# Cross-attention with an expert layer on one Trainium2 core: projections gathered into the even slots of a head pair, the weighing of values into the odd ones

## Chip, cores, metric

The kernel runs on one core of one Trainium2 chip. The metric is device time in microseconds, lower is better; the result is given against the kernel before, run on the same chip.

## What is computed

The reference, cut to what matters here (sizes: x is 2 x 512 x 256, the context 2 x 1024 x 256, 16 heads of 64):

```python
xn = layer_norm(x);  lat = layer_norm(xn, lat_g, lat_b);  ctx = layer_norm(ctx_1024, ctx_g, ctx_b)
q = heads(lat @ Wq);  k, v = split(heads(ctx @ Wkv))
k = concat([k1 * cos - k2 * sin, k2 * cos + k1 * sin])        # rotary, halves k1, k2 of each head
attn = softmax(clip(q @ k.T / 8, -11, 11))
x = x + (attn @ v) @ Wo + bo
# expert layer: each token goes to its best of 8 experts, at most 128 tokens each
gate, expert = top1(softmax(layer_norm(x) @ wg))
x = x + gate * (layer_norm(x) @ W[expert].T + b[expert])
```

## The kernel before

The program is written out by hand for each engine, with semaphores between them; nothing is scheduled by a planner. All large operands are split into a high and a low part in the `fp32r` type (`q_hi`, `q_lo` and so on), and a product is made of three matmuls: high by high, high by low, low by high.

The attention is done in 16 units (`UNITS`), one for each pair of heads and batch entry. A unit `u` has eight chunks of 128 keys, and a chunk is numbered `c = 8u + j`. The loop over a unit has four slots (`jj` 0 to 3) of two chunks. What TensorE (PE) does in it:

- `score(c)`: the scores of one chunk, for two heads at once, each head on 64 rows of the array (line 970; 3 pairs of matmuls). It runs two chunks ahead of the values.
- `project_k(w, half)`, `project_q(w)`, `project_v(group, p)`: projections for the next unit `w = u + 1` (keys in two halves of 512, lines 931 and 914) and a quarter of the values of the next group of two units (line 954). They use the whole array, 128 by 128, and share two PSUM banks in turn (`piece_bank`); each projection waits until the last but one has been read out of its bank. With V pieces there are five pieces to a unit.
- `weigh_values(c)`: probabilities by values, for two heads at once, each head on 64 columns of the array (line 983; 4 matmuls, two after each other for each head). `sum_probs(u)` is the sum of the probabilities (line 992), of the same form.

ScalarE (ACT) makes the exponentials of each chunk (`exp_scores`, line 467), copies values out of PSUM (`copy_v`), and casts the high parts of keys and queries (`high_k`, `high_q`) and of weights. VectorE (DVE) clips each chunk (line 684), adds it to a running sum (line 692), multiplies the keys by cosine and sine (`rope_terms`, lines 652 and 653), and makes the low parts (`low_k` line 657, `low_q` line 662, `low_v_weights` line 642, `low_qk_weights` line 637). GpSimd (POOL) only issues the exchange of the halves of the rotated keys, four accumulating DMAs for each half of the keys (`add_swapped`, line 350); `high_k` waits for their landing. SyncE (SP) issues the loads of the next weights, the exchange of the sums through DRAM (`turn_sums`, `spread_sums`), and, once the last key projection is done, the loads of `wo_sb` and `W_nat` (lines 302 and 303).

The waits that set the order around the change, each in the engine's own queue: a `score(8u + 4)` waits for `low_k(u, 1)`, `score(8u)` for `low_k(u, 0)` and `low_q(u)`; `weigh_values(c)` for the clip of chunk `c`; `exp_scores(c)` for the buffer of chunk `c - P_SLOTS`. In the last unit `wo_whole` (line 1019, the first half of the output projection) takes the place of the projections. After the loop come the rest of the output projection, the transposes of the expert weights and the experts.

## Time and profile before

| | |
|---|---|
| time, median of 3 runs | 501.0 us (500.81 to 502.05) |
| the profiled execution: its own time / its span | 500.61 us / 498.6 us |
| busy, of the span: PE, DVE, ACT, POOL | 93%, 83%, 47%, 30% |
| the chain that ended last: PE, DVE, DMA | 86%, 10%, 1% |
| granted TensorE clock, mean | 0.988 |

The span is the part of the execution that the trace covers; the execution's own time is 2.0 us more. Busy shares are averages over all stages. In rows of the timeline a matmul's duration overlaps the next one's, so that the distance between two starts is what a matmul costs, not its duration.

### The profile page before, as it was taken

How to read it: one execution, taken by the hardware profiler on the slowest of the kernel's cores; microseconds unless marked ns; L12 is line 12 of the kernel's file. 1: busy time of each engine (PE TensorE's matmuls, PEld its weight loads, DVE VectorE, ACT ScalarE, POOL GpSimd, SP SyncE). 2: the span in 40 equal slices, each digit the busy share in tenths (PEclk: the TensorE clock that was granted, in tenths of full speed). 3: DMA queues.
4: the chain of work that ended last, by engine and by line, in shares of the span. 5: the costliest groups of instructions: out<-in, count | busy, mean ns of one | idle time of the engine just before them, and what ended most of it. 6: DMA issues, size and time to landing. Idle time of an engine off the chain costs nothing.

```text
span 498.6 us, 7077 instructions
## 1 busy us (share of the span) xinstructions
PE 461.5 (93%) x2540; PEld 287.5 (58%) x2540; DVE 413.4 (83%) x678; ACT 234.1 (47%) x320; POOL 151.8 (30%) x174
## 2 busy tenths in 40 slices
PE   0267879999999999999999999999999999999997
PEld 0256545555555655455555656455555556988875
DVE  5999988878898897988898798979897765678876
ACT  1555726456454745555564646456454441612000
POOL 4658940506233232505142232406132200000000
PEclk9999789999999999999999999999999999999999
DMA  8904023314331332334134224214132900000011
GB/s 191 259 26 43 1 28 79 33 33 44 95 47 26 55 79 42 33 95 44 27 40 107 42 23 104 31 35 45 30 42 37 274 23 22 23 0 1 2 42 42
DMA packets 36273, 28.00 MB, mean 56 GB/s; under 512 B 16744, under 2 KB 30064, under 8 KB 36240
## 3 DMA queue, kind: packets, MB, share of 16 engines
q0 software_dynamic: 6320, 8.53, 16.4%
q1 hardware_dynamic: 29920, 19.03, 13.0%
q8 instruction: 20, 0.33, 0.3%
q14 instruction: 13, 0.11, 0.1%
HBM read 17.98 MB, written 1.11 MB: 38 GB/s over the span
## 4 chain that ended last, share of the span: by engine, by line
PE 86%; DVE 10%; DMA 1%; issue 1%; ACT 0%; SPq 0%; DVEq 0%
PE psum L983 24%; PE psum L970 19%; PE psum L931 10%; PE psum L954 9%; PE psum L1110 9%; PE psum L914 4%; PE psum L1019 3%; PE psum L992 3%; PE psum L1026 2%; DVE probs L588 2%; DVE bn L578 2%; DMA attn_T<-in_ctx_dram 1%; DVE var L585 1%; DVE probs L684 1%; PE psum L1134 1%
## 5 line engine op out<-in xcount | busy, mean ns | idle before, releaser
L350 POOL DMA_DIRECT2D k_rot<-k_sin x128 | 115.9, 1421 | 227.5 <-DVE k_rot L653 227.5
L467 ACT ACTIVATE probs<-psum 128x1024 f32<-128x1024 f32 x128 | 127.9, 1027 | 78.2 <-PE psum L970 77.8
L983 PE MATMUL psum<-probs,v_sb 128*64 128x512 f32 x512 | 124.4, 606 | 0.1
L684 DVE TENSOR_SCALAR probs<-probs 128x1024 f32<-128x1024 f32 x128 | 89.0, 701 | 42.0 <-ACT probs L467 41.9
L692 DVE TENSOR_TENSOR psum_acc<-psum_acc,probs 128x1024 f32<-128x1024 f32 x96 | 118.1, 1230 | 3.3
L983 PEld LDWEIGHTS psum<-probs,v_sb 128*64 128x64 f32 x512 | 31.2, 136 | 53.6 <-issue 39.1
L970 PE MATMUL psum<-q_hi,k_hi 64*128 64x512 f32 x256 | 58.2, 451 | 0.3 <-ACT probs L467 0.3
L970 PEld LDWEIGHTS psum<-q_hi,k_hi 64*128 64x128 f32 x256 | 24.3, 186 | 54.7 <-issue 49.0
L970 PE MATMUL psum<-q_lo,k_hi 64*128 64x512 f32 x256 | 51.2, 395 | 0.0
L970 PE MATMUL psum<-q_hi,k_lo 64*128 64x512 f32 x256 | 50.9, 392 | 0.0
L448 ACT CAST k_hi<-k_rot 128x512 fp32r<-128x512 f32 x32 | 19.8, 620 | 46.7 <-DMA k_rot<-k_sin 46.7
L954 PE MATMUL psum<-wv_h,ctxT_h 128*128 128x256 f32 x128 | 39.3, 307 | 0.0
L954 PE MATMUL psum<-wv_l,ctxT_h 128*128 128x256 f32 x128 | 36.0, 282 | 0.0
L954 PE MATMUL psum<-wv_h,ctxT_l 128*128 128x256 f32 x128 | 36.0, 281 | 0.0
L931 PE MATMUL psum<-ctxT_h,wqk_h 128*128 128x512 f32 x64 | 28.9, 451 | 4.7 <-DVE k_rot L653 2.6
L954 PEld LDWEIGHTS psum<-wv_h,ctxT_h 128*128 128x128 f32 x128 | 24.1, 189 | 10.0 <-issue 10.0
L970 PEld LDWEIGHTS psum<-q_hi,k_lo 64*128 64x128 f32 x256 | 24.6, 188 | 5.8
L970 PEld LDWEIGHTS psum<-q_lo,k_hi 64*128 64x128 f32 x256 | 24.7, 189 | 2.8
L657 DVE TENSOR_TENSOR k_lo<-k_rot,k_hi 128x512 fp32r<-128x512 f32 x32 | 21.9, 686 | 5.2 <-ACT k_hi L448 5.2
L1110 PE MATMUL psum<-WT_h,x_1Th 128*128 128x512 f32 x64 | 25.6, 401 | 0.0
L931 PE MATMUL psum<-ctxT_l,wqk_h 128*128 128x512 f32 x64 | 25.6, 400 | 0.0
L931 PE MATMUL psum<-ctxT_h,wqk_l 128*128 128x512 f32 x64 | 25.5, 399 | 0.0
(139 smaller groups left out, 701.8 us busy)
## 6 DMA issues: line engine op xcount, KB each, us to landing
k_rot<-k_sin POOLq DMA_DIRECT2D x128, 64.0 KB, 3.3
rden_b<-rden_scratch SPq DMA_DIRECT2D x32, 128.0 KB, 2.8
attn_T<-in_ctx_dram SPq DMA_DIRECT2D x4, 512.0 KB, 6.9
wqk_raw<-in_L_xattn_Wq_dram SPq DMA_DIRECT2D x8, 256.0 KB, 3.3
wqk_raw<-in_L_xattn_Wkv_dram SPq DMA_DIRECT2D x8, 256.0 KB, 3.6
wv_raw<-in_L_xattn_Wkv_dram SPq DMA_DIRECT2D x8, 256.0 KB, 3.7
W_nat<-in_L_ffn_W_dram SPq DMA_DIRECT2D x1, 2048.0 KB, 12.5
x_sb<-in_x_dram SPq DMA_DIRECT2D x2, 512.0 KB, 4.7
```

What stands on the lines that cost most here:

```text
L350: pool.dma_start(k_rot[to, half, :], k_sin[of, half, :], accum_op=ALU.add).then_inc(k_swapped[half], 16)
L448: nc.scalar.copy(k_hi[:, w % 2, keys_of(half)], k_rot[:, half, :]).then_inc(k_high, 1)
L467: nc.scalar.activation(probs[:, c % P_SLOTS, :, :], scores[c % 2], ACT.Exp, scale=SCALE).then_inc(exp_done, 1)
L657: nc.vector.tensor_tensor(k_lo[:, w % 2, keys_of(half)], k_rot[:, half, :], k_hi[:, w % 2, keys_of(half)].bitcast(FP32), ALU.subtract).the ...
L684: nc.vector.tensor_scalar(chunk(c), chunk(c), E_MIN, E_MAX, ALU.max, ALU.min).then_inc(clipped, 1)
L692: nc.vector.tensor_tensor(psum_acc[:, u % 2, :], prev, chunk(c), ALU.add).then_inc(summed, 1)
L914: last = nc.tensor.matmul(q_bank(w), w_, a, start=(n == 0), stop=(n == len(terms) - 1))
L931: last = nc.tensor.matmul(k_bank(w, half), w_, a, start=(n == 0), stop=(n == len(terms) - 1))
L954: last = nc.tensor.matmul(bank[:, t * GW:(t + 1) * GW], a, w_, start=(n == 0), stop=(n == len(terms) - 1))
L970: last = nc.tensor.matmul(scores[j % 2][:, h, :], k_[head_rows(h), u % 2, keys], q_[head_rows(h), u % 2, :], start=(n == 0), stop=(n == le ...
L983: last = nc.tensor.matmul(o_ps[head_rows(h), :], v_sb[:, u // 2 % 2, j, at + h * DHEAD:at + (h + 1) * DHEAD], probs[:, c % P_SLOTS, h, :], ...
L1110: last = nc.tensor.matmul(psum[:, ep, :], a, w_.rearrange("p e f -> p (e f)"), start=(n == 0), stop=(n == len(terms) - 1))
```

## The change

Nothing is computed otherwise; instructions stand in another order, and with them the semaphore counts and the numbers of the PSUM banks.

- PE: slot 0 of a unit now holds, behind the scores, the first half of the keys, a piece of the values, and the queries; slot 2 holds the second half of the keys and a piece of the values. Slots 1 and 3 hold no projection, and there the values of four chunks are weighed after each other. The queries now use the bank of the first half of the keys, and wait for its `rope_terms`. `sum_probs` moves from slot 0 to slot 1.
- The second half of the keys is cast and split (`high_k`, `low_k`) in slot 0 of the unit that uses it, not in slot 3 of the one ahead. ACT's `high_q`, DVE's `low_q` move to slot 1; the weights of the values are split in slot 3 of odd units, and for group 1 ahead of the loop.
- `clip_and_sum` is cut into `clip` and `add_to_sums`, so that other DVE work can stand between the two.
- `probs` has six buffers instead of four; the space comes from four small tensors that move on top of `cosT`.

```diff
         def q_bank(w):
-            return piece_bank(pieces_before(w) + (0 if w == 0 else 1))
+            return piece_bank(pieces_before(w) + (0 if w == 0 else 2))
...
         def k_bank(w, half):
-            order = (1, 2) if w == 0 else (0, 2)
+            order = (1, 2) if w == 0 else (0, 3)
             return piece_bank(pieces_before(w) + order[half])
...
                 return piece_bank(3 + p)
-            return piece_bank(pieces_before(2 * group - 1 + p // 2) + 3 + p % 2)
+            return piece_bank(pieces_before(2 * group - 1 + p // 2) + (1, 4)[p % 2])
...
                 scale_turned(1, g)
+            high_v_weights(1)
             exp_scores(0)
...
                         copy_o(u - 1)
+                    if jj == 1 and w < UNITS:
+                        high_q(w)
+                    if jj == 2 and u > 0:
+                        copy_den(u - 1)
+                    if jj == 3 and group < GROUPS:
+                        copy_v(group, 2 * (u % 2) + 1)
                     if c < ST * UNITS:
                         exp_scores(c)
-                    if jj == 1 and u > 0:
-                        copy_den(u - 1)
-                    if u % 2 == 0 and group < GROUPS:
-                        if jj == 0:
-                            high_v_weights(group)
-                        if jj == 2:
-                            high_qk_weights(group)
+                    if jj == 2 and w < UNITS:
+                        high_k(w, 0)
                     if c < ST * UNITS:
                         exp_scores(c + 1)
-                    if jj == 0 and w < UNITS:
-                        high_q(w)
-                    if jj == 1 and w < UNITS:
-                        high_k(w, 0)
-                    if jj == 3 and w < UNITS:
-                        high_k(w, 1)
-                    if jj >= 2 and group < GROUPS:
-                        copy_v(group, 2 * (u % 2) + jj - 2)
+                    if jj == 0 and u > 0:
+                        high_k(u, 1)
+                    if jj == 0 and group < GROUPS:
+                        copy_v(group, 2 * (u % 2))
+                    if jj == 2 and u % 2 == 0 and group < GROUPS:
+                        high_qk_weights(group)
+                    if jj == 3 and u % 2 and group + 1 < GROUPS:
+                        high_v_weights(group + 1)
             copy_o(LAST)
...
-            def clip_and_sum(c):
-                u, j = divmod(c, ST)
+            def clip(c):
                 dve.wait_ge(exp_done, c + 1)
                 nc.vector.tensor_scalar(chunk(c), chunk(c), E_MIN, E_MAX, ALU.max, ALU.min).then_inc(clipped, 1)
+
+            def add_to_sums(c):
+                u, j = divmod(c, ST)
                 if j >= 1:
...
             dve.wait_ge(turned_low_last, LAST_TURNS)
-            clip_and_sum(0)
-            clip_and_sum(1)
+            low_v_weights(1)
+            for c in range(2):
+                clip(c)
+                add_to_sums(c)
...
                     c = ST * u + 2 * jj + 2
+                    if jj == 1 and w < UNITS:
+                        low_q(w)
+                    if c < ST * UNITS:
+                        clip(c)
                     if jj == 2 and w < UNITS:
                         low_k(w, 0)
+                    if jj == 0 and w < UNITS:
+                        rope_terms(w, 0)
+                    if jj == 0 and u > 0:
+                        low_k(u, 1)
                     if c < ST * UNITS:
-                        clip_and_sum(c)
-                    if u % 2 == 0 and group < GROUPS:
-                        if jj == 0:
-                            low_v_weights(group)
-                        if jj == 2:
-                            low_qk_weights(group)
+                        add_to_sums(c)
                     if c < ST * UNITS:
-                        clip_and_sum(c + 1)
-                    if w < UNITS:
-                        if jj == 0:
-                            rope_terms(w, 0)
-                            low_q(w)
-                        if jj == 1:
-                            rope_terms(w, 1)
-                        if jj == 3:
-                            low_k(w, 1)
+                        clip(c + 1)
+                        add_to_sums(c + 1)
+                    if jj == 0 and u >= 2:
+                        norm_heads(u - 2)
+                    if jj == 2 and w < UNITS:
+                        rope_terms(w, 1)
+                    if jj == 2 and u % 2 == 0 and group < GROUPS:
+                        low_qk_weights(group)
                     if jj == 2 and u >= 1:
                         invert_sums(u - 1)
-                    if jj == 0 and u >= 2:
-                        norm_heads(u - 2)
+                    if jj == 3 and u % 2 and group + 1 < GROUPS:
+                        low_v_weights(group + 1)
             norm_heads(LAST - 1)
...
                 if w > 0:
-                    pe.wait_ge(v_copied, V_PIECES + 2 * (w - 1))
+                    pe.wait_ge(k_terms, 2 * (HALVES * w + 1))
                 cols = slice(b_ * N, (b_ + 1) * N)
...
                         pe.wait_ge(q_split, 1)
+                elif half == 0 and w == 1:
+                    pe.wait_ge(v_copied, V_PIECES - 1)
                 elif half == 0:
-                    pe.wait_ge(v_copied, V_PIECES + 2 * (w - 1) - 1)
+                    pe.wait_ge(k_terms, 2 * HALVES * w)
                 else:
-                    pe.wait_ge(k_terms, 2 * (HALVES * w + 1))
+                    pe.wait_ge(v_copied, min(V_PIECES + 2 * (w - 1) + 1, V_PIECES * GROUPS))
                 cols = slice(b_ * S + half * BANK, b_ * S + (half + 1) * BANK)
...
                     w = 2 * group - 1 + p // 2
-                    if p % 2 == 0:
+                    if p % 2:
                         pe.wait_ge(q_split, w + 1)
                     else:
-                        pe.wait_ge(k_terms, 2 * (HALVES * w + 2))
+                        pe.wait_ge(v_copied, V_PIECES + 2 * (w - 1))
                 bank = v_bank(group, p)
...
                         score(c + 3)
-                    if w < UNITS:
-                        if jj == 0:
-                            project_k(w, 0)
-                            project_q(w)
-                        if jj == 1:
-                            project_k(w, 1)
-                    else:
+                    if jj == 0 and w < UNITS:
+                        project_k(w, 0)
+                    if jj == 0 and group < GROUPS:
+                        project_v(group, 2 * (u % 2))
+                    if jj == 0 and w < UNITS:
+                        project_q(w)
+                    if jj == 2 and w < UNITS:
+                        project_k(w, 1)
+                    if jj == 2 and group < GROUPS:
+                        project_v(group, 2 * (u % 2) + 1)
+                    if jj % 2 == 0 and w == UNITS:
                         wo_whole(jj)
-                    if jj >= 2 and group < GROUPS:
-                        project_v(group, 2 * (u % 2) + jj - 2)
-                    weigh_values(c)
-                    weigh_values(c + 1)
-                    if jj == 0 and u > 0:
+                        wo_whole(jj + 1)
+                    if jj % 2:
+                        for n in range(c - 2, c + 2):
+                            weigh_values(n)
+                    if jj == 1 and u > 0:
                         sum_probs(u - 1)
```

The places in the queues on which the prediction rests follow, as the order of each engine's instructions. First PE, around the projection of the queries in slot 0 of a unit; before, they stand behind the first half of the keys and ahead of the values that are weighed (line 983) and the sum (line 992):

```order
L931 MATMUL psum<-ctxT_l,wqk_h 128x512
L931 MATMUL psum<-ctxT_h,wqk_l 128x512
L914 MATMUL psum<-xT_h,wqk_h 128x512
L914 MATMUL psum<-xT_l,wqk_h 128x512
L914 MATMUL psum<-xT_h,wqk_l 128x512
L914 MATMUL psum<-xT_h,wqk_h 128x512
L914 MATMUL psum<-xT_l,wqk_h 128x512
L914 MATMUL psum<-xT_h,wqk_l 128x512
L983 MATMUL psum<-probs,v_sb 64x512 x4
L992 MATMUL psum<-psum_acc,ones 64x512 x2
L970 MATMUL psum<-q_hi,k_hi 128x512 x2
```

In the changed program (its lines 922 queries, 964 values, 980 scores) the same projection stands behind a piece of the values:

```order
L964 MATMUL psum<-wv_h,ctxT_l 128x256
L964 MATMUL psum<-wv_h,ctxT_h 128x256
L964 MATMUL psum<-wv_l,ctxT_h 128x256
L964 MATMUL psum<-wv_h,ctxT_l 128x256
L922 MATMUL psum<-xT_h,wqk_h 128x512
L922 MATMUL psum<-xT_l,wqk_h 128x512
L922 MATMUL psum<-xT_h,wqk_l 128x512
L922 MATMUL psum<-xT_h,wqk_h 128x512
L922 MATMUL psum<-xT_l,wqk_h 128x512
L922 MATMUL psum<-xT_h,wqk_l 128x512
L980 MATMUL psum<-q_hi,k_hi 128x512 x2
L980 MATMUL psum<-q_lo,k_hi 128x512 x2
```

The queries have moved behind the V piece, and scores follow them directly. Next PE in slot 1, where before there are, from the last of the scores on, the second half of the keys and two chunks of values:

```order
L970 MATMUL psum<-q_hi,k_lo 128x512 x2
L931 MATMUL psum<-ctxT_h,wqk_h 128x512
L931 MATMUL psum<-ctxT_l,wqk_h 128x512
L931 MATMUL psum<-ctxT_h,wqk_l 128x512
L931 MATMUL psum<-ctxT_h,wqk_h 128x512
L931 MATMUL psum<-ctxT_l,wqk_h 128x512
L931 MATMUL psum<-ctxT_h,wqk_l 128x512
L983 MATMUL psum<-probs,v_sb 64x512 x4
L970 MATMUL psum<-q_hi,k_hi 128x512 x2
```

and in the changed program four chunks of values and the sum (lines 993 and 1002) between scores:

```order
L980 MATMUL psum<-q_lo,k_hi 128x512 x2
L980 MATMUL psum<-q_hi,k_lo 128x512 x2
L993 MATMUL psum<-probs,v_sb 64x512 x8
L1002 MATMUL psum<-psum_acc,ones 64x512 x2
L980 MATMUL psum<-q_hi,k_hi 128x512 x2
L980 MATMUL psum<-q_lo,k_hi 128x512 x2
L980 MATMUL psum<-q_hi,k_lo 128x512 x2
```

Between two blocks of scores one kind of work stands now, where there were two. Last DVE, slot 0 of an odd unit, before (684 clip, 692 sum, 642 weights of the values, 652 and 653 rotary terms, 662 `low_q`, 675 the normalising of a finished head pair):

```order
L684 TENSOR_SCALAR probs<-probs 128x1024
L692 TENSOR_TENSOR psum_acc<-psum_acc,probs 128x1024
L642 TENSOR_TENSOR wv_l<-wv_raw,wv_h 128x512
L684 TENSOR_SCALAR probs<-probs 128x1024
L692 TENSOR_TENSOR psum_acc<-psum_acc,probs 128x1024
L652 TENSOR_TENSOR k_sin<-psum,sinT 128x512
L653 TENSOR_TENSOR k_rot<-psum,cosT 128x512
L662 TENSOR_TENSOR q_lo<-psum,q_hi 128x512
L675 TENSOR_TENSOR attn_T<-o_raw,rden_b 128x512
L684 TENSOR_SCALAR probs<-probs 128x1024
```

and in the changed program (685, 696, 654 and 655, 659 `low_k`, 664, 677):

```order
L685 TENSOR_SCALAR probs<-probs 128x1024
L654 TENSOR_TENSOR k_sin<-psum,sinT 128x512
L655 TENSOR_TENSOR k_rot<-psum,cosT 128x512
L659 TENSOR_TENSOR k_lo<-k_rot,k_hi 128x512
L696 TENSOR_TENSOR psum_acc<-psum_acc,probs 128x1024
L685 TENSOR_SCALAR probs<-probs 128x1024
L696 TENSOR_TENSOR psum_acc<-psum_acc,probs 128x1024
L677 TENSOR_TENSOR attn_T<-o_raw,rden_b 128x512
L664 TENSOR_TENSOR q_lo<-psum,q_hi 128x512
L685 TENSOR_SCALAR probs<-probs 128x1024
```

The rotary terms now stand behind the first clip of the slot, and `low_k` of the second half of the keys behind them, ahead of the sum.

## Rows read from the trace of the kernel before

**Rows 1.** The page: the chain that ended last, share of the span by engine.

```profile
PE 86%; DVE 10%; DMA 1%; issue 1%; ACT 0%; SPq 0%; DVEq 0%
```

**Rows 2.** PE timeline, slot 2 of unit 5: start us, us, what.

```profile
184.40 0.50 PE L970 MATMUL psum<-q_hi,k_hi 64*128 64x512 f32 x2
184.74 0.40 PE L970 MATMUL psum<-q_lo,k_hi 64*128 64x512 f32 x2
...
186.00 0.38 PE L954 MATMUL psum<-wv_h,ctxT_h 128*128 128x256 f32 x1
...
187.62 1.94 PE L983 MATMUL psum<-probs,v_sb 128*64 128x512 f32 x8
189.49 0.50 PE L970 MATMUL psum<-q_hi,k_hi 64*128 64x512 f32 x2
```

**Rows 3.** PE timeline, slots 2 and 3 of unit 14, without a projection.

```profile
386.60 0.50 PE L970 MATMUL psum<-q_hi,k_hi 64*128 64x512 f32 x2
...
390.06 0.50 PE L970 MATMUL psum<-q_hi,k_hi 64*128 64x512 f32 x2
```

**Rows 4.** PE timeline, unit 5: values and sum in slot 0, keys in slot 1.

```profile
176.64 1.94 PE L983 MATMUL psum<-probs,v_sb 128*64 128x512 f32 x8
...
179.37 0.49 PE L970 MATMUL psum<-q_hi,k_hi 64*128 64x512 f32 x2
...
180.95 0.50 PE L931 MATMUL psum<-ctxT_h,wqk_h 128*128 128x512 f32 x1
...
182.21 0.39 PE L931 MATMUL psum<-ctxT_h,wqk_l 128*128 128x512 f32 x1
182.53 1.94 PE L983 MATMUL psum<-probs,v_sb 128*64 128x512 f32 x8
```

**Rows 5.** DVE timeline, unit 5: rotary terms, then clip, sum, clip.

```profile
177.89 0.69 DVE L652 TENSOR_TENSOR k_sin<-psum,sinT 128x512 f32<-128x512 f32 x1
178.49 0.68 DVE L653 TENSOR_TENSOR k_rot<-psum,cosT 128x512 f32<-128x512 f32 x1
...
186.96 0.69 DVE L684 TENSOR_SCALAR probs<-probs 128x1024 f32<-128x1024 f32 x1
187.68 1.23 DVE L692 TENSOR_TENSOR psum_acc<-psum_acc,probs 128x1024 f32<-128x1024 f32 x1
188.82 0.69 DVE L684 TENSOR_SCALAR probs<-probs 128x1024 f32<-128x1024 f32 x1
```

**Rows 6.** Timeline, unit 5: last matmul of the queries, and their cast.

```profile
176.32 0.39 PE L914 MATMUL psum<-xT_h,wqk_l 128*128 128x512 f32 x1
...
176.75 0.59 ACT L442 CAST q_hi<-psum 128x512 fp32r<-128x512 f32 x1 [1.71 <-PE psum L914]
```

**Rows 7.** Timeline, unit 0: rotary terms and what waited for them.

```profile
66.27 0.68 DVE L653 TENSOR_TENSOR k_rot<-psum,cosT 128x512 f32<-128x512 f32 x1
...
67.10 0.66 PE L931 MATMUL psum<-ctxT_h,wqk_h 128*128 128x512 f32 x1 [2.61 <-DVE k_rot L653]
```

**Rows 8.** Windows, busy us by engine, then PE's granted clock, DMA share, GB/s.

```profile
385.30:390.30 5.00, 5.00 (x30) 1.99 (x28) 4.93 (x8) 2.54 (x3) 1.36 (x2) 1.00 0.91 242
...
67.10:72.07 4.97, 4.97 (x14) 2.27 (x14) 4.90 (x7) 0.00 (x0) 3.64 (x4) 0.66 0.51 57
```

**Rows 9.** Timeline, DVE in unit 0: clips and a sum beside POOL's work.

```profile
56.60 2.19 DVE L684 TENSOR_SCALAR probs<-probs 128x1024 f32<-128x1024 f32 x2
...
61.66 1.63 DVE L692 TENSOR_TENSOR psum_acc<-psum_acc,probs 128x1024 f32<-128x1024 f32 x1
```

**Rows 10.** Timeline: casts of keys that waited for the exchange, and rotary terms.

```profile
184.72 0.62 ACT L448 CAST k_hi<-k_rot 128x512 fp32r<-128x512 f32 x1 [1.91 <-DMA k_rot<-k_sin]
...
387.96 0.68 DVE L653 TENSOR_TENSOR k_rot<-psum,cosT 128x512 f32<-128x512 f32 x1
...
397.70 0.62 ACT L448 CAST k_hi<-k_rot 128x512 fp32r<-128x512 f32 x1 [4.68 <-DMA k_rot<-k_sin]
```

**Rows 11.** Timeline: ScalarE's exponentials at the head of unit 5.

```profile
173.09 1.94 ACT L467 ACTIVATE probs<-psum 128x1024 f32<-128x1024 f32 x2 [0.30 <-PE psum L970]
```

More of the change, by code:

```diff
@@ L82, in xattn_moe_kernel @@
         v_sb = sb("v_sb", [PART, 2, ST, GW])
-        P_SLOTS = 4
+        P_SLOTS = 6
         probs = sb("probs", [PART, P_SLOTS, 2, N])
         psum_acc = sb("psum_acc", [PART, 2, 2 * N])
+        cos_space = here()
         cosT = sb("cosT", [PART, S])
@@ L123, in xattn_moe_kernel @@
         lmax = sb("lmax", [PART, NT])
-        shifted = sb("shifted", [PART, NT, E])
-        expd = sb("expd", [PART, NT, E])
         esum = sb("esum", [PART, NT])
         gate = sb("gate", [PART, NT])
-        first = sb("first", [PART, NT, E])
         fmax = sb("fmax", [PART, NT])
@@ L131, in xattn_moe_kernel @@
         mask_b = sb("mask_b", [PART, NT, E], BF16)
-        weight = sb("weight", [PART, NT, E])
         ctx_n = attn_T[:, 0:4, :].rearrange("p a (t d) -> p (a t) d", d=DIM)
@@ L142, in xattn_moe_kernel @@
         WT_l = over("WT_l", [PART, KT, E, DIM], ctx_space + w_bytes, FP32R)
+        shifted, expd, first, weight = [over(name, [PART, NT, E], cos_space + n * 4 * NT * E)
+                                        for n, name in enumerate(("shifted", "expd", "first", "weight"))]
         W_nat = over("W_nat", [PART, E * KT, DIM], x_space)
```

## Prediction

> **What bounds the kernel now.** I read the chain that ended last first: PE holds 86% of it, DVE 10% [rows 1]. Then the timeline of PE in one unit, start to start. Slot 2 of unit 5 begins with its scores at 184.40, goes over to the values' projection at 186.00 and to the weighing at 187.62, and ends at 189.49 [rows 2]. There is no wait in it; PE is the bound here. But not all of it is matmul. The first score pair takes 0.34 us to the next start (184.40 to 184.74) [rows 2]. The keys' six matmuls span 1.26 from first to last start, so that four gaps are 0.23 if the first is 0.34; from the last to the next kind of work it is 0.32 (182.21 to 182.53) [rows 4]. So a matmul of 512 columns costs 0.23, and a change of the kind of work (64 rows by 128, 128 by 128, 128 by 64) costs about 0.1 before and 0.1 behind its first matmul. That is what the change can save.
>
> **Price of a change of kind.** Scores of a slot: six pairs, 1.38 of work in 1.60. Weighing: 1.87 for four passes, and with the sum's two passes 2.73 (176.64 to 179.37) [rows 4]; a pass is thus 0.43, four are 1.72, and 0.15 is change. The slots of unit 14 that hold scores and weighing alone take 3.46 (386.60 to 390.06) [rows 3] against 5.09 with a projection [rows 2]: 0.36 of change in the short slot. The keys take 1.58 (180.95 to 182.53) [rows 4], 0.20 more than 1.38. So: scores 0.21, projection 0.20, weighing 0.15 for each block, 0.56 for each slot of today, 2.24 for a unit.
>
> **The change, PE.** A unit then has four blocks of scores, two of projections, two of weighing: 0.84 + 0.40 + 0.30 = 1.54. The sum follows the weighing as before and costs no change. That is 0.70 saved for each unit. No row shows scores right behind a projection at full clock; nearest are the scores behind the weighing, so I take their 0.1 and 0.1. The bounds: nothing of the 0.2 (two places a unit, 26 in units 1 to 13: 5 us less) and twice as much (5 us more). Unit 14, without a values' projection, saves only its two weighing blocks, 0.30; unit 15 saves 0.70.
>
> **The new wait of the queries.** They now use the bank of the first keys and wait for its `rope_terms`. In slot 0, counted from its first score: keys from 1.60, last matmul at 1.60 + 1.26 = 2.86, ended 0.39 later at 3.25. A reader of PSUM starts 0.04 behind the end (176.32 + 0.39, 176.75) [rows 6]: `k_sin` at 3.29, `k_rot` 0.60 later and 0.68 long [rows 5], 4.57; PE goes on 0.15 behind such an end (66.27 + 0.68, 67.10) [rows 7]: 4.72. The values' piece stands between and hides most: it starts at 3.09 and takes 1.43 (1.63 by the slots' difference less 0.20), so that the queries could go at 4.52. Wait 0.20, and 0.10 again for the first matmul: 0.30 a unit. Left are 0.40 a unit; times 13, **5.2 us** for units 1 to 13.
>
> Is DVE free at 3.29? Its clip of that slot waits for the exponential: the first score chunk ends near 1.0, and an exponential is about 1.0 (two take 1.94) [rows 11], so the clip, 0.72 to the next start, is over by 2.8. Of slots 2 and 3, from the first clip 2.1 into slot 2: four clips at 0.72, three sums at 1.14 (a sum stands 1.14 before the next start) [rows 5], `low_k`, two rotary terms at 0.60 each, 0.1 for the reciprocal, and in even units the weights, 1024 elements wide like a sum, 1.14: 9.3, over at 11.4. Slots 2 and 3 will last 4.6 and 5.2. So DVE is 1.6 late at the unit's start and free before the 2.1. ACT has eight exponentials of 1.0 and some seven casts of 0.6 [rows 10, 11] in 22 us and stays clear.
>
> **Unit 14.** Here the queries follow the first keys at once; they could go at 3.09 and get 4.72 + 0.10: 1.73. Slot 2 is only scores and keys, 3.18, and the next score (120) needs `low_k(15, 0)`, which now stands behind a clip: exponential 1.0 to 2.0, clip to 2.8, `low_k` 0.68, and 0.15: 3.65, a wait of 0.5 to 0.6. Minus 0.30, **+2.0 us**.
>
> **Unit 15.** `low_k(15, 1)` waits for the exchange of halves, which runs beside the 3 MB of `wo_sb` and `W_nat`. Before, under the same load, it was 9.06 from the end of `k_rot` (387.96 + 0.68) to the cast (397.70) [rows 10]. Now `k_rot` ends 7.8 into slot 2 of unit 14, hence the cast comes 16.9 into it, which is 8.0 into unit 15; plus 0.62, 0.68, 0.15 it is 9.4, where PE wants the score at 8.7 (1.6, and two `wo_whole` for 7.1). Wait 0.7 with the 0.1; it eats the 0.70: **0**. `wo_sb` itself is wanted some 7 us behind its issue; 5.0 us bring 242 GB/s, 1.2 MB [rows 8], more than its 1 MB.
>
> **The start.** Before, PE stood 2.61 us until `k_rot` of unit 1 ended [rows 7], and then ran at a mean granted clock of 0.66 until 72.07 [rows 8]: half clock (1.2 GHz) for most of it, 4.97 us for work that is 3.45 at 2.4 GHz, a loss of 1.5. Now the rotary terms come earlier by a sum (1.55), a clip (0.72) and a sum (1.14), and later by about 0.5, since the values' weights are split beside POOL's work, which stretches DVE (two clips 2.19, a sum 1.63) [rows 9]: 2.9 earlier. But PE then has more left in the unit: queries 1.48, three score blocks 4.80, twice four chunks weighed 7.2, keys and values 3.0, together 16.5; before, it had keys 1.58, three weighings 5.61, two score blocks 3.20, two values' pieces 3.26, together 13.6 at full clock. The 2.9 cancel. So the unit gets shorter by the lost 1.5 if the clock stays up, and by nothing if it does not. The wait of PE is again some 2.5 us, so I take the same dip: **0**; the bound is -1.5. The Trainium skill ("TensorE: Matmul & The Clock Gate", Part 1) says the array has a half-rate state to which idleness returns it; the trace agrees with its 0.66 behind the 2.61 us wait. By that rule the dip comes again, by a mere count of work it does not: 497.4 against 495.9.
>
> **Sum.** 0 - 5.2 + 2.0 + 0 = -3.2. The profiled execution took 500.6 (span 498.6), 0.4 under the median of 501.0 shown; 500.6 - 3.2 = **497.4 us**. Its own range, with the clock and the unknown switch each halfway, is 493 to 500.
>
> **Costed at nothing.** Six `probs` buffers: with them exponential `c` needs the weighing of `c - 6`, which is always a slot or more back; with four it would stall, so they only pay for the order. `sum_probs` a slot later: its reciprocal stands at the end of DVE's slot 2, some 8 us after. The ACT and DVE moves lie in those engines' idle time, above. If DVE fell 1 us further behind, each unit would pay 1 us at the queries.
>
> **Rivals.**
> *The wait of the queries is not there, or switching back to scores is cheap.* For it: the 0.20 is a small difference of large sums. Then 13 times 0.3 to 0.7 more: 489 to 493. Against: five measured links of the chain leave no room for zero. 0.12.
> *The waits and switches eat the whole gain.* If scores behind a projection cost twice, 0.2 more in 26 places, or DVE is some 0.3 late in every unit, the 5 us go: 500 to 502, no change. 0.17.
> *The exchange of the second keys under the weight loads; slower.* This is the other side. The cast `high_k(u, 1)` now stands in slot 0 of the unit that needs it. `k_rot` ends 7.8 into slot 2, and an exchange without other load takes 5.55 (178.49 + 0.68 to 184.72) [rows 5, 10]: 3.6 into the next unit. Score 8u + 4 is due when the queries end, at 4.72 + 1.5 = 6.3; less 0.15, `low_k` 0.68 and the cast 0.62, the exchange must be there by 4.8: a slack of 1.2 us. But the exchange now meets `spread_sums` in all units, and in odd ones the head of the next weights' loads. At the measured 9.06 under full load PE would wait 2.3 in each of 6 units: +13.8, 511 us. It decides from a landing of about 7.3 us on, where 6 times 0.55 is the gain. Against: 0.75 MB is a quarter of the load behind the 9.06, and its head meets only the last of four DMAs. 0.13 for a time above 502. The Trainium skill ("DMA: Bandwidth & Descriptors", Issuing engines are not separate DMA queues) holds that DMAs of all issuing engines run on the same 16 engines and interleave, POOL's with SP's. By that rule the exchange is slowed in every unit; by the unloaded row it isn't, and the sum above stands by the row.
> *PE's short waits at the queries, once a unit, bring the clock down.* Then each dip costs about 1.5, as at the start; at three or more units, slower: 502 to 515. Against: only the 2.61 us wait did so, these are 0.2, and unit 14's 1.7. 0.08.
>
> **Chances.** My forecast 0.50. A measurement of this kernel can tell 0.3%, 1.5 us, from no change. Faster: 0.50 + 0.12, less a little for the upper end of the forecast, 0.60. Same: 0.18. Slower: 0.13 + 0.08 and rounding, 0.22. The 8-in-10 range takes the cheap end of the first rival and the beginning of the slow ones: 491 to 505.
>
> **What the trace of after would show.** Eight blocks of kinds a unit, and a unit near 22.1 us instead of 22.5; a PE wait of 0.2 at line 922 for line 655, in every unit, 1.6 in unit 14; scores 0.32 behind a projection; `high_k` of the second keys waiting for the DMA 3.5 into a unit. Wrong would be: no wait at 922; waits of score 980 for `k_lo`, in odd units above all; a granted clock under 1 behind unit 1.

## The result, and the profile after

The changed kernel took 496.99 us (median of 5 runs, 496.77 to 498.64) against 501.0; the ratio is 0.992, with a 95% interval of 0.9901 to 0.994. The forecast was 497.4. The profiled execution took 496.77 us, its span is 494.7, so 3.9 less than before. Its page has, in the lines of busy time and of the last chain [rows 1]:

```profile
PE 457.2 (92%) x2540; PEld 293.7 (59%) x2540; DVE 408.5 (83%) x678; ACT 238.7 (48%) x320; POOL 145.5 (29%) x174
...
PE 81%; DVE 6%; POOL 3%; DMA 3%; SPq 2%; issue 2%; ACT 2%; DVEq 0%
```

PE is the bound still. The chain's 3% of POOL is new, and its DMA went from 1% to 3%: two key exchanges are now on it, those of units 1 and 15. PE's timeline of slot 0 in unit 5, start to start, answers to [rows 2, 4]:

```profile
170.18 0.50 PE L980 MATMUL psum<-q_hi,k_hi 64*128 64x512 f32 x2
170.52 0.40 PE L980 MATMUL psum<-q_lo,k_hi 64*128 64x512 f32 x2
...
171.76 0.50 PE L941 MATMUL psum<-ctxT_h,wqk_h 128*128 128x512 f32 x1
...
173.03 0.39 PE L941 MATMUL psum<-ctxT_h,wqk_l 128*128 128x512 f32 x1
173.26 0.28 PE L964 MATMUL psum<-wv_h,ctxT_h 128*128 128x256 f32 x1
...
174.57 0.28 PE L964 MATMUL psum<-wv_h,ctxT_l 128*128 128x256 f32 x1
174.89 0.47 PE L922 MATMUL psum<-xT_h,wqk_h 128*128 128x512 f32 x1
175.20 0.40 PE L922 MATMUL psum<-xT_l,wqk_h 128*128 128x512 f32 x1
...
176.12 0.39 PE L922 MATMUL psum<-xT_h,wqk_l 128*128 128x512 f32 x1
176.44 0.50 PE L980 MATMUL psum<-q_hi,k_hi 64*128 64x512 f32 x2
176.78 0.40 PE L980 MATMUL psum<-q_lo,k_hi 64*128 64x512 f32 x2
```

Keys go over to values at the usual 0.23. The queries start 0.32 behind the last matmul of the values, where the others stand 0.12 apart, and their own second matmul stands 0.31 behind the first, where 0.23 is usual: together 0.28 more than the work. The trace marks no wait there. The record of the last matmul of the values is 0.28 long, so it covers all but 0.04 of the time in which PE stood still, and only the distance of the starts shows it. Scores right behind a projection, of which no row of before told, start 0.32 behind its last matmul, and their second pair 0.34 behind the first, as at the other changes to scores. The rotary terms that the queries wait for, on DVE [rows 5]:

```profile
173.46 0.69 DVE L654 TENSOR_TENSOR k_sin<-psum,sinT 128x512 f32<-128x512 f32 x1 [0.52 <-PE psum L941]
174.06 0.68 DVE L655 TENSOR_TENSOR k_rot<-psum,cosT 128x512 f32<-128x512 f32 x1
```

They begin 3.28 into the slot (forecast 3.29), end at 4.56, and the queries go at 4.71 (forecast 4.72). In unit 14 no values' piece hides it, and the wait stands in the open; so does the one of unit 15 for the low part of the second keys, behind an exchange of 9.1 us [rows 10]:

```profile
373.57 0.47 PE L922 MATMUL psum<-xT_h,wqk_h 128*128 128x512 f32 x1 [1.47 <-DVE k_rot L655]
...
397.81 0.62 ACT L448 CAST k_hi<-k_rot 128x512 fp32r<-128x512 f32 x1 [5.15 <-DMA k_rot<-k_sin]
...
399.21 0.50 PE L980 MATMUL psum<-q_hi,k_hi 64*128 64x512 f32 x2 [0.73 <-DVE k_lo L659]
```

By stages, each from the first score of one unit to the next (starts of units 0, 1, 14, 15 and of the transposes behind the loop: before 55.98, 82.22, 374.29, 393.52, 422.22; after 58.17, 81.47, 368.85, 389.72, 418.39):

| | before | after | difference | forecast |
|---|---|---|---|---|
| up to unit 1 | 82.22 | 81.47 | -0.75 | 0 |
| units 1 to 13 | 292.07 | 287.38 | -4.69 | -5.2 |
| unit 14 | 19.23 | 20.87 | +1.64 | +2.0 |
| unit 15 | 28.70 | 28.67 | 0.0 | 0 |
| behind the loop | 76.4 | 76.3 | 0.0 | 0 |

Where I give a period of a unit below, it is the distance between two starts of `sum_probs`: 22.47 before, 22.07 after, the same in all units 2 to 13 to 0.02.

### The profile page after: what moved, and what is told of

Same layout as the page of the kernel before. It is cut to its first block, busy times and chain, and to the rows that moved or that the text cites. A ratio compares the mean times of both kernels' runs of the same rounds, so it can differ in the third digit from the quotient of the medians.

```text
span 494.7 us, 7075 instructions
## 1 busy us (share of the span) xinstructions
PE 457.2 (92%) x2540; PEld 293.7 (59%) x2540; DVE 408.5 (83%) x678; ACT 238.7 (48%) x320; POOL 145.5 (29%) x174
## 4 chain that ended last, share of the span: by engine, by line
PE 81%; DVE 6%; POOL 3%; DMA 3%; SPq 2%; issue 2%; ACT 2%; DVEq 0%
PE psum L993 22%; PE psum L980 18%; PE psum L941 9%; PE psum L1124 9%; PE psum L964 7%; PE psum L922 5%; PE psum L1002 3%; DMA k_rot<-k_sin 3%; PE psum L1036 2%; PE psum L1029 1%; SPq L282 1%; POOL ctxT_l L343 1%; DVE probs L685 1%; DMA wqk_raw<-in_L_xattn_Wkv_dram 1%; DVE rs_b L572 1%
## 5 line engine op out<-in xcount | busy, mean ns | idle before, releaser
L350 POOL DMA_DIRECT2D k_rot<-k_sin x128 | 110.9, 1465 | 234.1 <-DVE k_rot L655 234.1
L467 ACT ACTIVATE probs<-psum 128x1024 f32<-128x1024 f32 x128 | 126.0, 1024 | 25.5 <-PE psum L980 25.5
L993 PE MATMUL psum<-probs,v_sb 128*64 128x512 f32 x512 | 116.9, 598 | 0.0
L685 DVE TENSOR_SCALAR probs<-probs 128x1024 f32<-128x1024 f32 x128 | 87.6, 695 | 31.8 <-ACT probs L467 31.8
L993 PEld LDWEIGHTS psum<-probs,v_sb 128*64 128x64 f32 x512 | 33.9, 136 | 66.3 <-issue 60.6
L964 PE MATMUL psum<-wv_h,ctxT_h 128*128 128x256 f32 x128 | 36.5, 285 | 0.0
L460 ACT COPY den_sb<-psum 128x512 f32<-128x512 f32 x16 | 9.4, 587 | 48.3 <-PE psum L1002 48.3
L454 ACT COPY o_raw<-psum 128x512 f32<-128x512 f32 x16 | 9.4, 587 | 41.5 <-PE psum L993 41.5
L654 DVE TENSOR_TENSOR k_sin<-psum,sinT 128x512 f32<-128x512 f32 x32 | 22.0, 687 | 8.7 <-PE psum L941 8.7
L435 ACT COPY v_sb<-psum 128x512 f32<-128x512 f32 x32 | 18.8, 587 | 18.8 <-PE psum L964 18.7
```

Source lines behind the costliest of these rows:

```text
L350: pool.dma_start(k_rot[to, half, :], k_sin[of, half, :], accum_op=ALU.add).then_inc(k_swapped[half], 16)
L467: nc.scalar.activation(probs[:, c % P_SLOTS, :, :], scores[c % 2], ACT.Exp, scale=SCALE).then_inc(exp_done, 1)
L654: nc.vector.tensor_tensor(k_sin[:, half, :], bank, sinT[:, cols], ALU.mult).then_inc(k_terms, 1)
L685: nc.vector.tensor_scalar(chunk(c), chunk(c), E_MIN, E_MAX, ALU.max, ALU.min).then_inc(clipped, 1)
L964: last = nc.tensor.matmul(bank[:, t * GW:(t + 1) * GW], a, w_, start=(n == 0), stop=(n == len(terms) - 1))
L993: last = nc.tensor.matmul(o_ps[head_rows(h), :], v_sb[:, u // 2 % 2, j, at + h * DHEAD:at + (h + 1) * DHEAD], probs[:, c % P_SLOTS, h, :], ...
```

## Experiments

All are edits of the changed kernel. Times are medians, and ratios are to the kernel before, which ran beside them. It took 500.67, 501.71 and 500.0 us there, in three sets of four versions.

**Is it the number of switches?** The weighing goes back to pairs of chunks in every slot:

```diff
-                    if jj % 2:
-                        for n in range(c - 2, c + 2):
-                            weigh_values(n)
+                    weigh_values(c)
+                    weigh_values(c + 1)
```

> The changed kernel, but the values of two chunks are weighed in every slot again, as before the change; the projections stay in slots 0 and 2. A unit then has ten blocks of a kind instead of eight. Theory of the switches: two weighing blocks more at 0.15 us each and nothing else, 0.30 a unit, so a unit of 22.4 us instead of 22.1 and 4 to 5 us more in all, about 501. Rival, that the gain came from the longer block itself or from shorter waits and not from the count of switches: the unit stays within 0.1 of 22.1, 497 us.

It took 499.89 us, ratio 0.9976 (0.9958 to 0.9994). The period is 22.38 in units 2 to 13, 0.31 more than 22.07, where two blocks more at 0.15 make 0.30. The wait of the queries did not move: in unit 5 they start 4.71 into the slot and 0.32 behind the values, as in the changed kernel. So the 0.31 is the blocks. The theory holds by its period; the whole was 1 us under the 501 expected. It is shown that a block of weighing costs what the rows of before said; the 0.20 of a projection was not varied by itself.

**Do the six buffers matter?**

```diff
-        P_SLOTS = 6
+        P_SLOTS = 4
```

> The changed kernel with four buffers of probs instead of six. Theory in the prediction: with four, exponential c needs the weighing of c - 4, which in slot 1 has not been done when its scores are ready, so the exponentials are late by some 2 us there; whether PE feels it was not costed. A walk through the queues gives no wait of PE, since scores two slots on still find them done: 497. Rival: the late exponentials push the clips behind DVE's other work, PE waits for a clip or an exponential in slot 2 or 3 of each unit, 0.5 us or more each, over 504.

497.09 us, ratio 0.9929 (0.9906 to 0.9951), period 22.07. On ACT the exponentials of slot 1 do come late, by 2 us:

```profile
180.27 1.94 ACT L467 ACTIVATE probs<-psum 128x1024 f32<-128x1024 f32 x2 [2.07 <-PE psum L993]
```

and PE does not wait for them. The two buffers buy nothing here.

**The wait of the queries, taken away.** The values' piece comes first, then keys, then queries; the banks are dealt out anew, so that the queries wait for a copy of ACT. The cut leaves out what goes with it: ACT copies the piece ahead of the cast of the second keys, and DVE makes the rotary terms behind the first sum, the second clip and `low_k`.

```diff
-            order = (1, 2) if w == 0 else (0, 3)
+            order = (1, 2) if w == 0 else (1, 3)
...
-            return piece_bank(pieces_before(2 * group - 1 + p // 2) + (1, 4)[p % 2])
+            return piece_bank(pieces_before(2 * group - 1 + p // 2) + (0, 4)[p % 2])
...
-                    pe.wait_ge(k_terms, 2 * (HALVES * w + 1))
+                    pe.wait_ge(v_copied, min(V_PIECES + 2 * (w - 1) + 1, V_PIECES * GROUPS))
+                    pe.wait_ge(k_terms, 2 * HALVES * w)
...
-                    if jj == 0 and w < UNITS:
-                        project_k(w, 0)
                     if jj == 0 and group < GROUPS:
                         project_v(group, 2 * (u % 2))
+                    if jj == 0 and w < UNITS:
+                        project_k(w, 0)
```

> The changed kernel with slot 0 in the order values' piece, first half of the keys, queries, and the banks dealt out so that the queries wait for the copy of the values' piece and not for the rotary terms. ACT copies that piece ahead of the cast of the second keys, DVE makes the rotary terms behind the sum and the second clip. Theory: the wait of 0.1 us and the first matmul's 0.1 behind it, 0.2 to 0.3 a unit together, go in units 1 to 13, and 1.5 us go in unit 14, where no values' piece hides it: 4 to 5.5 us less, 492 to 493. Rival, that DVE is late there anyway and the wait only moves to the scores (for the low part of the second keys) or to a clip: 496 to 498.

491.41 us, ratio 0.9817 (0.9791 to 0.9843); period 21.76, 0.31 less. From first score to first score unit 14 took 19.90 instead of 20.87, and the wait in unit 15 went from 0.73 to 0.17. PE's timeline of slot 0, unit 5:

```profile
171.53 0.28 PE L965 MATMUL psum<-wv_h,ctxT_l 128*128 128x256 f32 x1
171.65 0.40 PE L940 MATMUL psum<-ctxT_h,wqk_h 128*128 128x512 f32 x1
...
172.81 0.39 PE L940 MATMUL psum<-ctxT_h,wqk_l 128*128 128x512 f32 x1
173.04 0.39 PE L923 MATMUL psum<-xT_h,wqk_h 128*128 128x512 f32 x1
173.26 0.39 PE L923 MATMUL psum<-xT_l,wqk_h 128*128 128x512 f32 x1
```

The three projections run on with 0.12 and 0.23 between starts; both parts of the 0.3 are gone, although DVE makes the rotary terms later than before. It was the bank. In units 2 to 13 the rival is wrong. In others it is right in part, since PE now waits for the low part of the second keys instead: 0.74 in unit 0, 1.78 in unit 1 and, in unit 14, the 0.66 of this row:

```profile
369.66 0.50 PE L981 MATMUL psum<-q_hi,k_hi 64*128 64x512 f32 x2 [0.66 <-DVE k_lo L659]
```

**The same wait, lengthened.** The rotary terms go behind the sum of the first clip:

```diff
-                    if jj == 0 and w < UNITS:
-                        rope_terms(w, 0)
-                    if jj == 0 and u > 0:
-                        low_k(u, 1)
                     if c < ST * UNITS:
                         add_to_sums(c)
+                    if jj == 0 and w < UNITS:
+                        rope_terms(w, 0)
+                    if jj == 0 and u > 0:
+                        low_k(u, 1)
```

> The changed kernel with the rotary terms of the first keys, in slot 0, behind the sum of the first clip instead of ahead of it. The sum ends its turn 4.0 us into the slot, so the terms start at 4.0 instead of 3.3. Theory that PE's queries hang on the end of the rotary terms with no slack: 0.7 us more in each of units 1 to 14, a unit of 22.8 us, 506 to 507. Rival, that the 0.1 us of wait seen there is no real chain but a fixed cost of the matmuls, and there is slack: under 2 us more, 497 to 499.

506.27 us, ratio 1.0093 (1.0066 to 1.012), slower than the kernel before. Period 22.72, so 0.65 more, and one and the same row in units 1 to 13:

```profile
156.67 0.47 PE L922 MATMUL psum<-xT_h,wqk_h 128*128 128x512 f32 x1 [0.69 <-DVE k_rot L655]
```

In unit 5 the rotary terms start 3.93 into the slot instead of 3.28. So DVE's 0.65 is paid by PE in full, and the 0.7 expected came. The whole gain of the change hangs on `clip` and `add_to_sums` being cut apart.

**The slack of the second keys' exchange.** Their rotary terms move from the end of slot 2 to slot 3:

```diff
+                    if jj == 3 and w < UNITS:
+                        rope_terms(w, 1)
                     if jj == 0 and w < UNITS:
                         rope_terms(w, 0)
...
-                    if jj == 2 and w < UNITS:
-                        rope_terms(w, 1)
```

The new place is behind the first clip of slot 3 and ahead of its sum, not behind both clips and the sum, as the text below has it. In the trace `k_rot` ends 0.4 us ahead of an odd unit's first score and 1.2 ahead of an even one's, instead of 2.2, so it comes 1.0 to 1.8 later.

> The changed kernel with the rotary terms of the second keys moved from the end of DVE's slot 2 to behind the clips and the sum of slot 3; their exchange starts later by 1 to 2.3 us. It measures the slack of the exchange, which the prediction put at 1.2 us. Theory: units behind an even unit (where the weights of the next group are split as well) wait some 0.8 us at their score 4 for the low part, the others hardly: periods alternate between 22.1 and 22.9, 6 us more in all, 502 to 503. Rival, that the exchange is already at its limit because of the loads beside it: all units wait, 1 us or more each, over 510.

516.53 us, ratio 1.0298 (1.0271 to 1.0325): 14 us above what I expected. PE waited 2.3 to 3.7 us for the low part in units 3, 5, 7, 9, 11, and not at all in unit 13, which follows an even unit too. From the end of `k_rot` to the cast it took 7.6 to 9.1 us in those five and 5.1 to 5.4 in the others from 1 to 14. What sets the five apart is SyncE, which issues the next weights' loads in them, 0.6 to 0.7 us behind the first DMA of the exchange. Those for unit 1 went out 2.1 us ahead of its exchange, and it took 5.3.

```profile
171.23 0.68 DVE L655 TENSOR_TENSOR k_rot<-psum,cosT 128x512 f32<-128x512 f32 x1
...
172.20 3.14 POOL L350 DMA_DIRECT2D k_rot<-k_sin  x4 [13.95 <-DVE k_rot L655]
...
172.75 0.58 SPq L251 DMA_DIRECT2D wqk_raw<-in_L_xattn_Wq_dram  x1
```

The five waits make 14.2 us, and the five long periods are 20.3 longer than 22.07. The rest is the clock: in the 4 us behind the waits of units 5, 9 and 11 the mean granted clock was 0.60, 0.50 and 0.57, mostly half clock (1.2 GHz). In unit 9, the wait and the window of 4 us behind it (PE, PEld, DVE, ACT, POOL busy, granted clock):

```profile
277.01 0.79 PE L980 MATMUL psum<-q_hi,k_hi 64*128 64x512 f32 x2 [3.70 <-DVE k_lo L659]
...
277.00:281.00 4.00, 3.99 (x16) 2.33 (x18) 3.96 (x5) 2.25 (x3) 0.00 (x0) 0.50 0.02 4
```

My theory that only the start would move fell. A new one took its place, that the loads and the exchange contend.

**The same with the loads out of the way.** On top of the last edit:

```diff
                 if u % 2 and (u + 3) // 2 < GROUPS:
+                    sp.wait_ge(k_split, HALVES * (u + 1))
                     load_qk((u + 3) // 2)
```

> The same as e6_second_terms_later (rotary terms of the second keys behind slot 3's clips, which took 516.5 us with waits of 2.3 to 3.7 us in units 3, 5, 7, 9 and 11 alone), but the weight loads of odd units are issued only when the low part of the second keys is made, so that they cannot meet its exchange. Theory of contention: the exchange took 7.6 to 9.1 us in just the units in which the loads were issued beside it, and 5.2 in the others; with the loads away it lands in 5.2 everywhere, those waits go, and every unit lasts 22.1: 497 to 499. Rival, that the later terms cost the wait in these units by themselves (DVE splits the other weights in the even units ahead of them): the waits stay, 510 or more.

496.28 us, ratio 0.9921 (0.9892 to 0.995): 20 us less by one wait on an engine that computes nothing. The exchange now takes 5.1 to 5.6 us in units 1 to 14 and the period is 22.07, with a single wait of 0.21 in unit 9. The same unit 5:

```profile
168.85 0.68 DVE L656 TENSOR_TENSOR k_rot<-psum,cosT 128x512 f32<-128x512 f32 x1
...
174.67 0.62 ACT L449 CAST k_hi<-k_rot 128x512 fp32r<-128x512 f32 x1 [1.77 <-DMA k_rot<-k_sin]
...
176.04 0.39 SPq L251 DMA_DIRECT2D wqk_raw<-in_L_xattn_Wq_dram  x1
```

The cast stands 4.7 to 4.8 us behind the first score of odd units and PE does not wait; in unit 9 it stood at 5.1 and PE waited 0.2. So the limit is 4.9 where 4.8 was forecast.

**Unit 15's exchange, and the expert weights.** First, `W_nat` behind the sums' exchange:

```diff
-                    sp.dma_start(W_nat[:, :, :], W_v).then_inc(W_loaded, 16)
                 if u > 0:
                     spread_sums(u - 1)
+                if w == LAST:
+                    sp.dma_start(W_nat[:, :, :], W_v).then_inc(W_loaded, 16)
```

> The changed kernel with the load of the expert weights (W_nat, 2 MB) issued behind the sums' exchange of unit 13 instead of ahead of it. Theory: the exchange of the second half of unit 15's keys then meets 1 MB instead of 3, lands near 5.5 us instead of 9, and PE's wait of 0.7 us for its low part in unit 15 goes: 0.7 to 0.8 less, 496.2. Rival, that this wait comes from ACT's or DVE's order and not from the load: unchanged.

499.01 us, ratio 0.9965 (0.9945 to 0.9984), and the wait rose from 0.73 to 1.85: both theories missed. The load now fell right on the exchange, which took 10.3 us instead of 9.1 (POOL's and SyncE's rows are the issues):

```profile
390.13 3.59 POOL L351 DMA_DIRECT2D k_rot<-k_sin  x4 [11.59 <-DVE k_rot L656]
...
392.53 0.59 SPq L306 DMA_DIRECT2D W_nat<-in_L_ffn_W_dram  x1
...
401.49 0.50 PE L981 MATMUL psum<-q_hi,k_hi 64*128 64x512 f32 x2 [1.85 <-DVE k_lo L660]
```

Then the load behind the last exchange:

```diff
+                if w == UNITS:
+                    sp.wait_ge(k_split, HALVES * UNITS)
+                    sp.dma_start(W_nat[:, :, :], W_v).then_inc(W_loaded, 16)
                 if u > 0:
                     turn_sums(u - 1)
```

> The changed kernel with the load of the expert weights issued only when the last key exchange has been used (e4 issued it behind the sums' exchange, right beside the key exchange, which then took 10.3 us instead of 9.1, and PE's wait rose from 0.73 to 1.85). Theory: now only wo_sb's 1 MB is ahead of the key exchange; it lands in under 7 us and the wait of 0.73 is gone: 0.7 less, 496.3. Rival, that wo_sb alone keeps the exchange at 8 us or more: the wait stays above 0.3.

495.89 us, ratio 0.9914 (0.9882 to 0.9947). The exchange took 6.1 us and the wait is gone; from the sum in unit 14 to the one in unit 15 it is 23.33 against 24.12, 0.8 less:

```profile
394.67 0.62 ACT L450 CAST k_hi<-k_rot 128x512 fp32r<-128x512 f32 x1 [2.09 <-DMA k_rot<-k_sin]
395.32 0.69 DVE L661 TENSOR_TENSOR k_lo<-k_rot,k_hi 128x512 fp32r<-128x512 f32 x1 [2.92 <-ACT k_hi L450]
396.04 0.39 SPq L298 DMA_DIRECT2D W_nat<-in_L_ffn_W_dram  x1
```

The intervals of the two whole times overlap; the waits settle it.

**The first weights of the values' group 1** go behind the first exponentials on ACT, and in the same way behind the first clips on DVE:

```diff
-            high_v_weights(1)
             exp_scores(0)
             exp_scores(1)
+            high_v_weights(1)
```

> The changed kernel with the weights of the values' group 1 cast and split behind the first two exponentials and clips instead of ahead of them. Theory: the first exponential comes 0.6 us earlier and two clips beside GpSimd's work come 1 us earlier, while the rotary terms that PE waits for in unit 0 stay where they are; between 0 and 0.6 us less, 496.4 to 497. Rival, that the values' piece of slot 0 now waits for the split weights: 0.5 to 1.5 us more.

496.55 us, ratio 0.9901 (0.9874 to 0.9928), no difference that can be told from the changed kernel. In its trace, that of the slowest of its six runs (498.96), PE waits 1.97 us in unit 0 for the split weights instead of the rotary terms: the rival's wait, but in place of another one.

**Faster versions.** The values' piece first with the expert weights later in the wrong place:

> The values' piece first in slot 0 and the expert weights' load later, both together on the changed kernel. Theory: the two gains add, 4 to 5.5 and 0.7 us: about 492. Rival, that the second is hidden once unit 14 is shorter, because the exchange of unit 15 then has less time: the same as the values' piece first alone, or 0.5 more.

492.38 us, ratio 0.9817 (0.9784 to 0.9851), with a wait of 1.62 in unit 15. The second gain did not come, but the rival's reason is not the one: the load fell on the exchange as above, and it took 10.0 us. With the right place:

> The values' piece first in slot 0 (e3, 491.4) and the expert weights behind the last key exchange (e10). Theory: the two gains add: 490.5 to 491.5; unit 15's wait for the low part, 0.17 in e3's trace, is gone. Rival, that the later load makes its own reader wait at the end: 493 or more.

490.02 us, ratio 0.9808 (0.9773 to 0.9842), no wait in unit 15. And with the eight additions of the bias, which GpSimd makes besides issuing the exchanges, moved out of unit 0:

```diff
-            for t in range(NT):
-                last = nc.gpsimd.tensor_tensor(x_sb[:, t, :], x_sb[:, t, :], bo_b[:, :], ALU.add)
...
+                t = w - 3
+                if 0 <= t < NT:
+                    last = nc.gpsimd.tensor_tensor(x_sb[:, t, :], x_sb[:, t, :], bo_b[:, :], ALU.add)
```

> As e11, and GpSimd's eight additions of the output bias, which run from 52.5 to 61.2 us beside DVE's first clips, are made one by one in units 2 to 9. Theory: DVE's first clips take 0.7 us instead of 1.1 and its sums 1.2 instead of 1.6, the waits of units 0 and 1 (0.7 and 1.8 us in e3's trace) get shorter and the granted clock falls less there: 1.5 to 3 us less than e11, 488 to 490. Rival, that GpSimd's additions then stretch DVE or delay a key exchange in the units they move to: periods above 21.8 there, and no gain.

488.15 us, ratio 0.9756 (0.9731 to 0.9781), the lowest median; its interval still overlaps the one of the version ahead of it. DVE's first clips take 0.69 each, where two take 2.37 there, and `wv_l` takes 0.69 instead of 1.05. Units 0 and 1 together last 43.7 us against 45.8, as a wait of 0.95 in unit 0 is gone and the one of unit 1 went from 1.79 to 0.64.

The clock is no part of this. The same window, in this trace, in that of the version without this last edit, and in that of the changed kernel (PE, PEld, DVE, ACT, POOL busy, granted clock); their first scores of unit 0 start at 56.29, 55.80 and 58.17:

```profile
58.17:67.10 8.93, 8.93 (x52) 5.67 (x52) 8.84 (x11) 4.20 (x6) 3.72 (x4) 1.00 0.19 21
```

```profile
58.17:67.10 8.93, 8.93 (x50) 5.16 (x48) 8.86 (x10) 3.70 (x5) 5.02 (x7) 1.00 0.04 4
```

```profile
58.17:67.10 8.93, 8.50 (x42) 6.33 (x43) 8.77 (x11) 3.98 (x5) 5.02 (x6) 0.79 0.07 7
```

The window is at full clock with the additions in unit 0 as well. In the units to which the additions moved, the period alternates between 21.76 and 21.86: the rival is there too, at 0.1 us in every second of them.

## Why the prediction was right, point by point

- *Price of a change of kind*: right. 0.70 a unit saved, less 0.3 of new wait, gives 0.40; measured 22.47 - 22.07 = 0.40. The experiment with pairs measured the weighing block alone at 0.155 (0.31 for two), the estimate being 0.15. The unknown switch, scores behind a projection, cost the 0.1 and 0.1 taken. The 0.20 of a projection's block rests on this sum and on the distances of starts. The Trainium skill ("TensorEngine Tiling (Array Packing)", Key Properties) says that changing the tiling mode drains the engine; the traces agree, with about 0.1 us ahead of each block and 0.1 behind its first matmul, and none from keys to values, which have one form (0.23).
- *The wait of the queries*: right, to 0.01 us at both ends, and shown by its removal (-0.31) and its lengthening (+0.65). The sign that was named for it, a wait of 0.2 at line 922 in every unit, is not in the trace as a wait; it had to be read from the starts.
- *Units 1 to 13*: -4.69 for -5.2. The difference is mostly a wait of 0.35 in unit 1 for the low part of the second keys, whose exchange took 7.5 us beside the first weight loads. I had looked at that exchange as a rival only in the steady state.
- *Unit 14*: +1.64 for +2.0. The queries go 4.72 into the unit, as reckoned, 1.47 of it shown as idle; the term that was too large is the wait for `low_k(15, 0)`, 0.2 by the starts (0.15 shown as idle) instead of 0.5 to 0.6.
- *Unit 15*: right, 0.73 of wait for the 0.7 reckoned.
- *The start*: **this step missed**. I had 2.5 us of wait at the queries and the dip of the clock behind it; the trace has 0.43 and no dip there, since PE was itself late: its scores of unit 0 began at 58.17 instead of 55.98, at half clock. What was reckoned as zero is -0.75. But this stage differs from one execution to the next by more than the term. Six of the variants have the same work up to this wait, but for the number of buffers in one of them. With the changed kernel they show 0.43, 1.90, 1.90, 1.93, 2.73, 2.91 and, with four buffers, 3.32 us of it. Where the wait was 2.73 and more, the granted clock fell behind it as forecast, to 0.66 to 0.78 from 65 to 70 us; where it was 1.93 or less it was 1.00 there. Of four buffers:

```profile
64.60 0.47 PE L922 MATMUL psum<-xT_h,wqk_h 128*128 128x512 f32 x1 [3.32 <-DVE k_rot L655]
...
65.00:70.00 5.00, 5.00 (x22) 2.92 (x22) 3.01 (x4) 0.59 (x1) 2.91 (x4) 0.66 0.52 54
```

In these seven traces unit 1 begins between 81.47 and 82.77, with 82.22 before. So they lie on both sides of the 0 that was forecast, and the -0.75 is that of one pair of profiles. What makes the executions differ is open. The bound of -1.5 held it.
- *Rivals*: that switches or waits eat the gain, no. That the exchange of the second keys meets the loads: the mechanism is real and its limit of 4.8 us right to 0.1, but in the changed kernel the exchange ends before the loads matter (5.6 to 6.3 us from `k_rot` to the cast in units 2 to 14, against 5.8 to 5.9 before), because `k_rot` ends 4 us ahead of their issue. Moved 1.0 to 1.8 us later it cost waits of up to 3.7 us. I had reckoned six sets of loads at 2.3 us of wait each, from the 9.06 of full load. An exchange of that length came in the later version, 7.6 to 9.1, but in five units, and the waits were larger, as it also began later; that is not a test of the 2.3. The Trainium skill ("DMA: Bandwidth & Descriptors", Issuing engines are not separate DMA queues) holds that all DMAs share 16 engines and interleave; the traces agree, with 5.2 us alone and 7.6 to 9.1 beside the loads.
- *Clock dips from the short waits*: none; the granted clock is 1.00 from 70 us to the end of the loop, behind the 1.47 of unit 14 as well. Behind longer waits they do come, as in the version with the later second terms, where they took some 6 us.
- *The total*: 497.4 for 496.99 is in part luck. By stages the misses are +0.5, -0.4 and -0.75, and they cancel in part.

## What to carry to other kernels

Where PE is the bound, count its blocks by tile form, not only its matmuls: gathering blocks of one form gave 0.15 to 0.2 us for each block saved, and what that is worth can be read from any pair of neighbouring starts. When work is gathered, look at what used to stand between a producer and the reader of its bank; the order within the gathered block then decides, and here the order values, keys, queries gave 5.6 us on top of the 4.0 of the change itself. Before a DMA is moved closer to its reader, look at what other queues issue in the same few microseconds, and let those wait for it.

## What I had not expected of the hardware

- 0.75 MB of weight loads issued 0.6 us behind the first of an exchange's four accumulating DMAs of 64 KB stretched it from 5.2 us to 7.6 to 9.1; a 2 MB load issued 2.4 us behind its first DMA stretched the last exchange to 10.3, against 6.1 where it was issued behind it.
- A wait of PE of 0.2 us is not shown as one: it is read from the distance of starts (0.32 for 0.12), and takes another 0.1 behind the first matmul (0.31 for 0.23).
- Beside GpSimd's additions of 128 by 256 DVE's clips took 1.1 to 1.2 us instead of 0.69, and its split of the weights 1.04 instead of 0.69.
- Behind waits of PE of 2.6 to 3.7 us the granted clock was 0.50 to 0.60 over 4 us in three units of one trace, and behind waits of 2.3 and 2.4 us there it stayed at 1.00. Yet with the values' piece first a wait of 1.78 in unit 1 was followed by 0.72 over 6 us, and in the version with the expert weights behind the exchange as well one of 1.79 by 1.00.
